# Relative attention: keys and queries loaded two steps ahead, values with their own signal, reads in one piece per partition, products over 128 rows

## The diff under test

Queries and keys (`load`) are issued two steps ahead, once the current step's content products are done, and the values (`load_values`) are issued one step ahead under a signal of their own, `v_loaded`, which TensorE waits for ahead of a step's first value product. `shifted` has its rows laid with the 32 columns between tiles kept, so `fetch` reads 17,280 contiguous bytes per partition, where it read 8 pieces of 2,048. `qv` has a buffer for each parity of step, and `qv` and `r` are cleared first, so the products of `wide_bank` run over all 128 rows with zeros in the rows that don't count, where they ran over 48.

```diff
--- before.py
+++ after.py
@@ -1796,12 +1797,12 @@
 
         qu = sb("qu", [P, 2, G, L], BF16)
         k = sb("k", [P, 2, G, L], BF16)
-        qv = sb("qv", [P, G, L + 2], BF16)
+        qv = sb("qv", [P, 2, G, L + 2], BF16)
         r = sb("r", [P, NG // 2, G, 2 * L], BF16)
         v9 = sb("v9", [P, 2, NT, G * VW])
         ident = sb("ident", [P, P])
         wide = sb("wide", [P, 2, 2, CW])
-        shifted = sb("shifted", [P, 2, TG, L])
+        shifted = sb("shifted", [P, 2, TG * W])
         mx = sb("mx", [P, TG])
         probs = sb("probs", [P, 2, NT, L])
         osb = sb("osb", [P, G, P])
@@ -1813,6 +1814,7 @@
         consts = sem("consts")
         pad_set = sem("pad_set")
         loaded = [sem("loaded0"), sem("loaded1")]
+        v_loaded = [sem("v_loaded0"), sem("v_loaded1")]
         qv_loaded = [sem("qv_loaded0"), sem("qv_loaded1")]
         r_loaded = sem("r_loaded")
         wide_ps = sem("wide_ps")
@@ -1851,20 +1853,22 @@
                 for dst, src in ((qu, qu_stacks), (k, k_stacks)):
                     sp.dma_start(dst[0:SK, j % 2, :, :],
                                  src.rearrange("b r (g h) t -> b g r h t", h=G)[it, j]).then_inc(loaded[j % 2], 16)
+
+            def load_values(it, j):
                 sp.dma_start(v9[:, j % 2, :, :], v9_in.rearrange("b p t (g v) -> b g p t v", g=NG)[it, j])\
-                    .then_inc(loaded[j % 2], 16)
+                    .then_inc(v_loaded[j % 2], 16)
 
             def load_queries(it, j):
                 at = ROWS * (j % 2)
-                sp.dma_start(qv[at:at + SK, :, 0:L], qv_stacks.rearrange("b r (g h) t -> b g r h t", h=G)[it, j])\
+                sp.dma_start(qv[at:at + SK, j % 2, :, 0:L], qv_stacks.rearrange("b r (g h) t -> b g r h t", h=G)[it, j])\
                     .then_inc(qv_loaded[j % 2], 16)
 
             def fetch(it, j, c):
 
                 sp.wait_ge(sent[j % 2][c], 16 * uses(it, j))
                 src = skew_dram[j % 2][c]
-                sp.dma_start(shifted[:, j % 2, HT * c:HT * (c + 1), :],
-                             bass.AP(tensor=src.tensor, offset=src.offset + P - 1, ap=[[CW - 1, P], [W, HT], [1, L]]))\
+                sp.dma_start(shifted[:, j % 2, HT * W * c:HT * W * (c + 1) - Q],
+                             bass.AP(tensor=src.tensor, offset=src.offset + P - 1, ap=[[CW - 1, P], [1, HT * W - Q]]))\
                     .then_inc(skewed[j % 2][c], 16)
 
             def after(it, j, by):
@@ -1874,7 +1878,7 @@
                 n = STEP * it + j
                 if left >= 1:
                     sp.wait_ge(head_done, G * n + 2)
-                    load(*after(it, j, 1))
+                    load_values(*after(it, j, 1))
                 if not first:
                     store(n - 1)
                 if left >= 1:
@@ -1884,6 +1888,9 @@
                 if left >= 2:
                     sp.wait_ge(keys_ps, TG * n + HT)
                     fetch(*after(it, j, 2), 0)
+                if left >= 2:
+                    sp.wait_ge(ac_ps, TG * (n + 1))
+                    load(*after(it, j, 2))
                 if left >= 4:
                     sp.wait_ge(wide_ps, 2 * NBK * (n + 3))
                     load_queries(*after(it, j, 4))
@@ -1894,26 +1901,31 @@
                     sp.dma_start(ctx_out[n, :, :, b * P:(b + 1) * P].rearrange("h r i -> r h i"),
                                  osb[Q * b:Q * b + VW, :, :]).then_inc(stored, 16)
 
+            sp.wait_ge(pad_set, 1)
             load_queries(0, 0)
             load_queries(0, 1)
+            sp.wait_ge(pad_set, 2)
             sp.dma_start(ident[:, :], ident_in).then_inc(consts, 16)
             for s in range(2):
                 sp.dma_start(r[ROWS * s:ROWS * s + SK, :, :, :],
                              r_stack.rearrange("r (o g h) t -> g r o h t", g=2, h=G)[s]).then_inc(r_loaded, 16)
-            sp.wait_ge(pad_set, 3)
+            sp.wait_ge(pad_set, 4)
             load(0, 0)
+            load_values(0, 0)
             sp.sem_inc(stored, 64)
             for c in range(2):
                 fetch(0, 0, c)
             sp.wait_ge(wide_ps, 2 * NBK)
             load_queries(0, 2)
+            load(0, 1)
             fetch(0, 1, 0)
             sp.wait_ge(wide_ps, 4 * NBK)
             load_queries(0, 3)
             steps(step, sp)
             store(NI - 1)
             for s in range(2):
-                sp.wait_ge(loaded[s], 48 * (NI // 2))
+                sp.wait_ge(loaded[s], 32 * (NI // 2))
+                sp.wait_ge(v_loaded[s], 16 * (NI // 2))
                 sp.wait_ge(qv_loaded[s], 16 * (NI // 2))
                 for c in range(2):
                     sp.wait_ge(sent[s][c], 16 * (NI // 2))
@@ -1931,7 +1943,6 @@
                     pe.wait_ge(wide_sb, turn - (BANKS - 1))
                     pe.sem_inc(bank_marks, 1)
                 lo, hi = BANK * bk, min(BANK * bk + BANK, CW)
-                rows = slice(ROWS * s, ROWS * s + SK)
                 for v in range(HT):
                     u = HT * c + v
                     h, b = u // NT, u % NT
@@ -1944,8 +1955,8 @@
                             if frm < to:
                                 at = frm - start + L - Q - q0
                                 last = pe.matmul(ps[Q * a:Q * a + Q, frm - lo:to - lo],
-                                                 qv[rows, h, q0 + one:q0 + one + Q],
-                                                 r[rows, g // 2, h, at:at + to - frm],
+                                                 qv[:, s, h, q0 + one:q0 + one + Q],
+                                                 r[:, g // 2, h, at:at + to - frm],
                                                  start=True, stop=True, skip_group_check=True)
                 last.then_inc(wide_ps, 1)
 
@@ -1960,13 +1971,15 @@
                 pe.wait_ge(exp_done, TG * n + u + 1)
                 for j in range(NT):
                     last = pe.transpose(ps_keys[u % 2][:, j * P:(j + 1) * P],
-                                        shifted[:, s, u, j * P:(j + 1) * P], ident[:, :])
+                                        shifted[:, s, W * u + j * P:W * u + (j + 1) * P], ident[:, :])
                 last.then_inc(keys_ps, 1)
 
-            def value_head(n, s, h):
+            def value_head(n, s, h, use=None):
 
                 pe.wait_ge(exp_done, TG * n + NT * (h + 1) + 2)
                 if h == 0:
+                    pe.wait_ge(v_loaded[s], 16 * use)
+                    pe.sem_inc(bank_marks, 1)
                     pe.wait_ge(out_sb, n + 1)
                 for j in range(NT):
                     for b in range(NT):
@@ -1983,7 +1996,7 @@
                         content_tile(n, s, u + 2)
                     elif left >= 1:
                         if u + 2 == TG:
-                            pe.wait_ge(loaded[1 - s], 48 * uses(it + (j + 1) // STEP, (j + 1) % STEP))
+                            pe.wait_ge(loaded[1 - s], 32 * uses(it + (j + 1) // STEP, (j + 1) % STEP))
                         content_tile(n + 1, 1 - s, u + 2 - TG)
                     turn_tile(n, s, u)
                     if left >= 2:
@@ -1995,21 +2008,21 @@
                     if u == 1 and not first:
                         value_head(n - 1, 1 - s, G - 1)
                     if u % NT == 1 and u > NT:
-                        value_head(n, s, u // NT - 1)
+                        value_head(n, s, u // NT - 1, uses(it, j))
 
             pe.wait_ge(consts, 16)
 
             for ps in (ps_out, *ps_wide):
                 for j in range(NT):
                     last = pe.transpose(ps[:, j * P:(j + 1) * P], ident[:, :], ident[:, :])
-            pe.wait_ge(pad_set, 3)
+            pe.wait_ge(pad_set, 4)
             pe.wait_ge(r_loaded, 32)
             for n in range(2):
                 pe.wait_ge(qv_loaded[n], 16)
                 for c in range(2):
                     for bk in range(NBK):
                         wide_bank(n, n, n, c, bk)
-            pe.wait_ge(loaded[0], 48)
+            pe.wait_ge(loaded[0], 32)
             content_tile(0, 0, 0)
             content_tile(0, 0, 1)
             steps(step, pe)
@@ -2075,20 +2088,19 @@
                         dve.wait_ge(skewed[s][u // HT], 16 * uses(it, j))
                     dve.wait_ge(ac_ps, TG * n + u + 1)
                     dve.sem_inc(marks, 1)
-                    dve.tensor_tensor_reduce(out=shifted[:, s, u, :], in0=ps_ac[u % 2][:, :],
-                                             in1=shifted[:, s, u, :], scale=1.0, scalar=LOWEST,
+                    dve.tensor_tensor_reduce(out=shifted[:, s, W * u:W * u + L], in0=ps_ac[u % 2][:, :],
+                                             in1=shifted[:, s, W * u:W * u + L], scale=1.0, scalar=LOWEST,
                                              op0=ALU.add, op1=ALU.max, accum_out=mx[:, u:u + 1])\
                         .then_inc(ac_used, 1)
                     take_maximum(n, s, u)
 
             def take_maximum(n, s, u):
                 dve.wait_ge(ac_used, TG * n + u + 3)
```

(5 more changed lines are left out.)

## What the kernel has to compute

```python
q = (w @ Wq.T).reshape(B, Lq, H, d_head).transpose(0, 2, 1, 3)
k = (w @ Wk.T).reshape(B, Lq, H, d_head).transpose(0, 2, 1, 3)
v = (w @ Wv.T).reshape(B, Lq, H, d_head).transpose(0, 2, 1, 3)
rp = (r @ Wr.T).reshape(2 * Lq - 1, H, d_head).transpose(1, 0, 2)
AC = jnp.einsum('bhid,bhjd->bhij', q + u_bias[None, :, None, :], k)
BD = jnp.einsum('bhid,hjd->bhij', q + v_bias[None, :, None, :], rp)
BD = _rel_shift(BD)
attn = jax.nn.softmax((AC + BD) * scale, axis=-1)
out = jnp.einsum('bhij,bhjd->bhid', attn, v)
```

## Baseline

| | before |
|---|---|
| median of 3 runs (range) | 2204.28 us (2189.57 to 2207.71) |
| the profiled execution's own time | 2203.24 us |
| its span in the trace | 2201.5 us |
| TensorE busy | 1600.2 us (73%) |
| VectorE busy | 1297.3 us (59%) |
| ScalarE busy | 1055.4 us (48%) |
| mean granted TensorE clock | 0.844 |
| HBM traffic, read and written | 218.59 MB and 203.03 MB |

### One profiled run, no edit

One profiled execution on the slowest core, in us unless ns is written; L12 is line 12 of the kernel. 1 busy time (PEld: TensorE's weight loads), 2 busy tenths in 40 slices (PEclk: granted clock), 3 DMA queues, 4 the chain that ended last, 5 costly groups with the idle time before them and its releaser, 6 DMA issues. The chain is left out here.

```text
span 2201.5 us, 53937 instructions
## 1 busy us (share of the span) xinstructions
PE 1600.2 (73%) x19079; PEld 991.7 (45%) x19079; DVE 1297.3 (59%) x3126; ACT 1055.4 (48%) x2028; POOL 343.9 (16%) x659
## 2 busy tenths in 40 slices
PE   5532447777754999996536998687879787899647
PEld 2211214444433666663223555454546454555423
DVE  4774277667635666764314766474657565667636
ACT  4332316656722333222325766465657565667333
POOL 2232325545441000001300000000000000000023
PEclk8766659989966999998757988797989898889869
DMA  1114722222144121212889999898999999899621
GB/s 38 43 40 140 236 58 63 60 55 62 38 131 155 65 84 53 105 54 81 267 226 332 373 344 345 296 342 284 348 338 341 351 323 352 274 346 350 193 83 57
DMA packets 190973, 425.29 MB, mean 193 GB/s; under 512 B 37328, under 2 KB 86384, under 8 KB 181328
## 3 DMA queue, kind: packets, MB, share of 16 engines
q1 hardware_dynamic: 167776, 242.57, 35.5%
q10 hardware_dynamic: 12240, 150.28, 16.8%
q0 software_dynamic: 10720, 29.11, 5.1%
HBM read 218.59 MB, written 203.03 MB: 192 GB/s over the span
## 5 line engine op out<-in xcount | busy, mean ns | idle before, releaser
L2078 DVE CUSTOM_DVE_ANT_0 r_shifted<-r_ps_ac,r_shifted 128x512 f32<-128x512 f32 x512 | 351.9, 687 | 343.5 <-PE r_ps_ac L1955 327.0
L2044 ACT ACTIVATE r_probs<-r_ps_keys 128x512 f32<-128x512 f32 x512 | 309.7, 605 | 275.0 <-PE r_ps_keys L1962 249.5
L2023 ACT ACTIVATE r_wide<-r_ps_wide 128x512 f32<-128x512 f32 (+1 forms) x576 | 329.8, 590 | 102.1 <-PE r_ps_wide L1946 101.2
L1962 PE MATMUL r_ps_keys<-r_ident,r_shifted 128*128 128x128 f32 x2048 | 334.1, 288 | 7.5 <-issue 5.5
L1962 PEld LDWEIGHTS r_ps_keys<-r_ident,r_shifted 128*128 128x128 f32 x2048 | 273.8, 149 | 56.4 <-issue 15.4
L1946 PE MATMUL r_ps_wide<-r_r,r_qv 48*32 48x96 bf16 (+12 forms) x6144 | 238.3, 257 | 77.3 <-issue 67.2
L2086 DVE TENSOR_SCALAR r_shifted<-r_shifted,r_mx 128x512 f32<-128x512 f32 x512 | 249.2, 487 | 18.3
L1955 PE MATMUL r_ps_ac<-r_k,r_qu 128*128 128x512 bf16 x512 | 211.7, 414 | 60.8 <-DMA r_v<-v 32.8
L860 ACT ACTIVATE c_probs<-c_ps_keys 128x512 f32<-128x512 f32 (+1 forms) x384 | 174.8, 530 | 154.6 <-PE c_ps_keys L786 154.5
L1946 PEld LDWEIGHTS r_ps_wide<-r_r,r_qv 48*32 48x32 bf16 x6144 | 103.6, 95 | 179.0 <-issue 177.1
L1422 ACT ACTIVATE e_silu<-e_ps_a 128x1024 f32<-128x1024 f32 x64 | 65.7, 1027 | 216.1 <-PE e_ps_a L1355 215.9
(11 more groups left out here) (214 smaller groups left out, 2157.0 us busy)
## 6 DMA issues: line engine op xcount, KB each, us to landing
skew<-r_wide ACTq DMA_DIRECT2D x64, 2224.0 KB, 11.8
r_shifted<-skew SPq DMA_DIRECT2D x64, 2048.0 KB, 18.0
e_weight_all<-weights SPq DMA_DIRECT2D x8, 2048.0 KB, 7.4
c_qk<-qk_stacks POOLq DMA_DIRECT2D x64, 192.0 KB, 3.7
stack<-d_part SPq DMA_DIRECT2D x96, 128.0 KB, 2.7
qk_stacks<-b_part SPq DMA_DIRECT2D x48, 128.0 KB, 3.6
qk_stacks<-b_part POOLq DMA_DIRECT2D x48, 128.0 KB, 3.7
stack<-d_part POOLq DMA_DIRECT2D x48, 128.0 KB, 3.7
```

Source lines behind the costliest of these rows:

```text
L1962: last = pe.transpose(ps_keys[u % 2][:, j * P:(j + 1) * P], shifted[:, s, u, j * P:(j + 1) * P], ident[:, :])
L2023: act.activation(wide[:, s, c, lo:hi], ps_wide[bk % BANKS][:, 0:hi - lo], ACT.Copy).then_inc(wide_sb, 1)
L2044: act.activation(probs[:, h % 2, :, b * P:(b + 1) * P], ps_keys[u % 2][:, :].rearrange("p (j i) -> p j i", j=NT), ACT.Exp, scale=SCALE).th ...
L2078: dve.tensor_tensor_reduce(out=shifted[:, s, u, :], in0=ps_ac[u % 2][:, :], in1=shifted[:, s, u, :], scale=1.0, scalar=LOWEST, op0=ALU.add ...
```

## On the chip

New time over old: 0.990, so faster.

| | before | after |
|---|---|---|
| median of 11 runs (range) | 2200.3 us (2188.28 to 2210.02) | 2177.42 us (2165.26 to 2184.68) |
| ratio, 95% interval | | 0.990 (0.9871 to 0.9928) |
| the profiled execution's own time | 2203.24 us | 2180.48 us |
| its span | 2201.5 us | 2178.6 us |
| first to last content product of the stage | 1170.5 to 2069.5 us | 1173.3 to 2046.1 us |

The account below looks back on a forecast made before the run. Nearly full DMA engines and a TensorE full except at stalls were taken to bound the relative stage together. From 2204 us, minus 33 (load wait), minus 22 (long reads, clock), plus 6 (clearing) gave 2155 us, range 2100 to 2220.

Parts of the forecast that it names:

- The wait for loads, 33 us: Relative stage, TensorE's content product: its wait for the loads, 32.8 us in 11 waits, all on the path, is removed.
- The step more: Relative stage, loads: queries and keys have a step more to land, with the stage at about 27.5 us a step.
- The long reads with the clock, 22 us: Relative stage's reads: at the writes' rate about 85 us less engine time, mostly slack; 22 us counted, with the better clock.
- Products over 128 rows, "nothing": TensorE's products taken over 128 rows have the same columns, so no change in time was counted.
- Clearing two more buffers, 6 us: Ahead of the first products, clearing two more buffers costs about 6 us.
- The pace without stalls: Relative stage, first stretch: VectorE does 18 tiles, 24.5 us a step; stalls and lower clock cost about 3 us a step.
- The bad stretch: Relative stage: a stretch with TensorE busy 12.29 of 27.5 us at clock 0.63, said to lose half.
- The strongest way to the other side: TensorE's issue stalls: instructions pass long reads and writes, each half as long again or more; about 2240 us (slower by over 1%: 0.18).

## Review

### Why the prediction was half right

The forecast was 2155 us, 49 us below the 2204 us it started from: 33 us for a wait for loads, 22 us for long reads together with a better clock, and 6 us of cost for clearing buffers. Measured were 2177.42 us against 2200.3, 23 us off. The direction was right, the size was not: one term is not there and another is about half.

**The main cause.** The larger part of the gain came from the order of the loads, and it is the only part that alone gave a change clear of zero. With the new order alone the kernel took 2188.5 us, ratio 0.991 (0.9868 to 0.9952), which is 20 us, with 11 to 29 allowed. With the new order and the products over 128 rows, but the reads short as before, it took 2189.76 us, ratio 0.9924 (0.9897 to 0.9951). The signal for the values is not enough by itself: with it alone the kernel took 2203.77 us, ratio 1.0013 (0.9987 to 1.0039), and TensorE waited 21 us for the keys instead of the values. How the rest of the gain divides is open. The table takes the stage from its first to its last content product, one trace of each kernel, in us; the last column has all waits of TensorE for a DMA, those at the stage's start too.

| kernel | stage | TensorE busy | waits on issue | waits for loads |
|---|---|---|---|---|
| before | 899.0 | 752.0 | 98.0 | 41.9 |
| new order alone | 884.7 | 747.1 | 94.5 | 31.7 |
| long reads alone | 898.3 | 755.2 | 107.7 | 33.2 |
| 128 rows alone | 895.9 | 728.9 | 123.6 | 38.3 |
| new order and 128 rows | 880.3 | 727.6 | 95.2 | 41.1 |
| whole change | 872.8 | 724.5 | 122.7 | 23.7 |

By these rows the order alone is 14 of the 26 us of the stage. In the whole change TensorE's busy time fell by 27.5 us and its waits for loads by 18, and its waits on issue grew by 25.

**The wait for loads, 33 us: too large, on a premise that did not hold.** The forecast took all of the 32.8 us off, because queries and keys would have a step more. In the whole change 15.2 us of waiting for keys remain, and in the new order alone 18.5 us, plus 20.3 us in which VectorE waits for the reads, where it had waited 4.9. What the new order alone took off the whole kernel is 20 us by the ratio, 14 by its trace. The step more is not there. The loads for two steps on are issued late in a step, those for one step on had been issued early in the next, and so the median time from the issue of the keys to their need grew from 17.1 to 19.9 us only; that of the values, awaited later, grew from 16.3 to 27.3 us. Meanwhile the keys took longer to land, 16.1 us by the median instead of 11.0. They are small (192 KB) but go through the same queue as reads of over 2 MB: in the profile after, keys issued at 1479.08 us were still awaited at 1501 us, 22 us later, with a read issued 1 us ahead of them. That the backlog in the DMA engines is what keeps the loads late was shown by leaving half of every read out: the keys then landed in 8.5 us, TensorE waited for no load after 1200 us, and the kernel fell a further 1.4%, to 2142.53 us. That is 31 us, more than the 17 us of waits for loads in that stretch; where the other 14 us came from is open.

**The long reads with the clock, 22 us: the step that failed.** The forecast took the reads' rate up to the writes' 412 GB/s, saving 85 us of engine time, and counted 22 us of it. The queue with the reads went from 307 to 344 GB/s only, with 5.5% more bytes to read, so its engine time fell by 31 us. Of the gain in time nothing was seen: with the long reads alone the kernel took 2203.96 us, ratio 1.0027 (0.9997 to 1.0058). The reads landed 4.2 us sooner (18.0 to 13.8), the writes beside them 1.9 us later (11.9 to 13.8), and the load on which TensorE waited no sooner (13.2 and 13.0 us); and VectorE had waited for the reads themselves only 4.9 us in the kernel before. Beside the new order, where that wait is 22.4 us with short reads and 0.8 with long ones, they are worth 5 us by the ratios, which is not told from zero. The Trainium skill, "DMA: Bandwidth & Descriptors", section "Queues, rings and completion order", says that a DMA engine takes turns between its queues by the packet. The trace agrees in kind: when one queue's pieces grew from 2,048 to 17,280 bytes, its transfers landed sooner and the other queue's later.

**Products over 128 rows, "nothing": nearly right in time, wrong in what they do.** With them alone the kernel took 2197.88 us, ratio 0.9977 (0.9951 to 1.0004). But the granted clock rose from 0.842 to 0.857 on the mean, and TensorE's busy time fell by 23 us in the stage. In that trace the waits on issue grew by 26 us and took this up. With the new order and the same products they were 95 us, so that the products cause them is not shown.

**Clearing two more buffers, 6 us: too large.** The first wide product starts at 1142.17 us instead of 1140.40, 1.8 us later in the span, and the first content product 2.8 us later (1173.3 and 1170.5 us).

**The pace without stalls, misread.** The forecast gave VectorE 1.26 us a tile and found 18 tiles in the undisturbed stretch from 1200 to 1227.5 us, a pace of 24.5 us a step. VectorE has 60 instructions there, three to a tile, so 20 tiles and 22 us a step: the durations overlap at their ends (tiles start 1.13 us apart where VectorE is not held up), and must not be added. The stage of 899 us is 28.1 us a step, so by this pace stalls and low clock cost about 6 us a step, not 3, and the change's 0.8 us a step is a small part of them. The bad stretch that the forecast used as its example (1502.5 to 1530 us, clock 0.63) is a turn of the loop: two waits on issue of 5.42 and 4.84 us, with products at the lower level of the clock. After the change the same stretch has 7.32 and 4.29 us and clock 0.60. Five such pairs cost about 50 us and come back at each jump. The Trainium skill, "Runtime: NRT & Kernel Launch", section "Instruction fetch mechanics", says that a taken branch to code outside what is held makes the engine wait for a fetch by DMA, while crossing from one block of instructions to the next is mostly hidden. The place and the period of these waits agree with the first; that they are this fetch is argued from place and period, since no run here moved the jump.

**The strongest way to the other side**, that long reads hold instructions up and the time ends near 2240 us, did not come about: 2203.96 us with long reads alone, issue waits 107 us against 96. With half of the reads left out the pair at the loop's turn stood as before (5.89 and 4.56 us), so these waits don't follow the traffic of the reads. What sets the shorter ones stays open.

### What to carry to other kernels

When an engine waits for a small load, look at what stands ahead of it in its queue: here 192 KB took 11 us to land by the median, and 16 to 22 us after the change, behind 2 MB reads. The new order of loads paid while making the large reads faster did not. Measure the room of a load from its issue to its need, in us: a load issued "a step earlier" by its number won 3 us of 28. A wait on the last of several loads is not won by giving that one its own signal alone, as the next to last becomes the wait. And before long stalls are counted as gain, plot where they stand: those that recur at the loop's turn are not the data's.

### What the runs showed that was not expected

- Taking the same products over 128 rows instead of 48, with zeros in the rest, raised TensorE's mean granted clock: 0.850 to 0.862 in ten runs against 0.831 to 0.849 in 27 of the kernel before on the same chip. Time hardly followed (0.9977). The new order alone, with products over 48 rows, reached 0.847 to 0.858, so the rows are not the only thing that moves this clock.
- TensorE waits about 10 us in two parts at each turn of the loop. In the kernel after, the 25 us around three of the turns (1498 to 1523, 1610 to 1635 and 1725 to 1750 us) have a granted clock of 0.55, 0.73 and 0.59, so in two of them it is mostly at the lower of its two levels, 1.2 GHz; the 25 us from the first product of the pair on have 0.74 to 0.80.
- Reads in longer pieces made the writes of another queue land later (11.9 to 13.8 us, and 11.8 to 14.1 beside the new order) at a nearly unchanged DMA share (0.95 and 0.94, and 0.96 and 0.94).
